# Moving the preparation of two stages across block borders in a two-layer transformer kernel

## Chip, cores and metric

One core of a Trainium2 chip runs the whole program. The metric is device time in microseconds, the median of several executions; the profile is of one more execution. Engines are written as the profile writes them: PE (TensorE), DVE (VectorE), ACT (ScalarE), POOL (GpSimd) and SP (the queue that issues the DMAs).

## What is computed

The input is x, 4 sequences of 512 tokens with 256 features. Two layers follow, each an attention and a feed-forward part, each part behind a layer norm with per-sequence modulation and in front of a gated residual. Cut to what matters here:

```python
# layer 0, feed-forward: a small recurrent "thought" per sequence
thought = layer_norm(h)[:, -1, :] @ agg_w + agg_b
for _ in range(4):
    t = gelu(layer_norm(thought) @ d1_w + d1_b)
    thought = thought + (t @ d2_w + d2_b)
x = x + gb * layer_norm(h + sigmoid(h @ gate_w + gate_b) * (thought @ bc_w + bc_b))
# layer 1, attention, 16 heads of 128: scores against five channel rolls of q, mixed by w_mix
h = layer_norm(x) * (1 + ca) + sa
x = x + ga * (attention(h) @ wo.T + bo)          # "last residual"
# layer 1, feed-forward with ternary weights
h = layer_norm(x) * (1 + cb) + sb                # "features"
gate, up = split(h @ ternary(w_gate_up))
x = x + gb * (rms_norm(silu(gate) * up) @ ternary(w_proj))   # "net"
```

## The kernel before, in words

Work is ordered by hand. Each engine has its own instruction stream in each *block*; a block ends when all engines are done with it, and then one barrier for the block and one more for each call of `sems` (line 88, barrier in line 95) are passed before the next block's first instruction. Seven blocks run one after the other (`build`, line 2222): input and first norm; 16 head pairs of layer 0's attention; `residual_features`; `middle`; `shifted_attention`; a block of five phases (`transpose_ternary`, `statistics`, `add_attention1`, `normalise`, `to_features`); and `ffn1` with `store`.

`middle` (line 1014) holds the thought chain (line 1279): four serial steps of small PE, ACT and DVE operations, beside which PE computes the gate and POOL adds a bias to one batch of x each (line 1479). After it come the output norm, the transposes to feature order, and for each batch b the norms of q and k by way of Gram matrices: `products`, `totals`, `spread` on PE, `times_h` and `mean_squares` on DVE, `rrms` (line 1509) on POOL, `copy_spread` on ACT. Meanwhile SP loads the first head's weights (line 1070).

`shifted_attention` (line 1532) loops over 16 heads and in each over 4 batches, 64 units u. The first head's weights are made ready at its start: DVE mixes five roll matrices into one (L1913 to L1918) and scales it (L1822), PE multiplies Wq by it (`mix`), DVE copies (L1829), ACT and POOL split the result in a high and a low part (L1762, L1935), and POOL zeroes `acc` (L1968). Then v, q and k of unit 0 are projected and the unit loop begins with its scores (L1680). In each unit PE runs: scores, output projection of the unit before, q and k of the next, transposes of the probabilities, v of the next, attend. DVE runs: low part of the last output (L1879), masked scores and their scaled minimum (L1889, L1893, ACT's exponential waits for it), the sums into `acc` (L1856), in batch 2 a comparison of ternary weights (L1865 to L1873), q and k out (L1837, L1846), and a copy of the second half of the transposed probabilities (L1911), for which attend waits. POOL runs: v of the next unit (L1943), in batch 0 the low part of Wo, in batch 2 that of the next head's Wq and Wk, in batch 3 four ternary steps (L1954).

The sixth block adds the residual on DVE (L1983, L1986) with a bias from POOL (L1993), takes statistics (L295, L298), normalises on ACT (L332), transposes to features (L357), modulates (L368, L382), splits (L386, L378, L396), and transposes the ternary weights (48 transposes L2022, ACT copies L2029). `ffn1` (line 2032) runs 32 units n of (batch, eighth of the hidden layer): PE projects gate and up (L2065, L2066), ACT takes the sigmoid (L2114), DVE makes silu and h (L2149, L2154), ACT the high part and the squares (L2119, L2121), DVE the low part (L2161), POOL sums the squares (L2185), and PE projects out three units behind (L2086, L2087). PE may project unit n only once DVE has h of unit n-2:

```python
        def project(n):
            b, f = units[n]
            reach(pe, s_h, n - 1)
```

A waiting instruction holds back all that is behind it in its engine's stream.

## Time and profile before

| | us |
|---|---|
| median of 3 executions | 1782.48 |
| lowest, highest | 1781.38, 1783.04 |
| the profiled execution, its own time | 1781.59 |
| its span, first to last instruction | 1779.6 |
| mean granted PE clock | 0.964 |

| engine | busy us | share of the span |
|---|---|---|
| PE | 1644.2 | 92% |
| DVE | 1128.9 | 63% |
| ACT | 750.5 | 42% |
| POOL | 724.5 | 41% |

A timeline row is: start in us from the span's start, duration in us, engine, line, operation, output and inputs, how many such instructions in a row were merged, and in brackets the idle time before with what released the engine. The duration of a merged row is that of all of them together. In the windows, the granted clock is 1.00 at 2.4 GHz and 0.50 at 1.2 GHz.

### The profile page before, as it was taken

What the parts mean: (1) busy time and instruction counts of PE and PEld (TensorE: products, weight loads), DVE (VectorE), ACT (ScalarE), POOL (GpSimd) and SP (SyncE); (2) the same over time, 40 slices, a digit from 0 to 9 for tenths busy, and PEclk for the clock granted to TensorE, in tenths of its full rate; (3) what the DMA queues carried; (4) which work ended last, traced back from release to release, by engine and by line L of the source; (5) the groups of instructions that cost most, each with busy time, mean ns of one, the idle gap of its engine ahead of it and who ended that gap; (6) DMA issues with size and microseconds to landing.
All of it is one profiled execution on the core that took longest, in us unless ns stands there. A gap on an engine that the chain in (4) does not pass through costs nothing. (4 is left out here: it accounts for less than half of the span.)

```text
span 1779.6 us, 38326 instructions
## 1 busy us (share of the span) xinstructions
PE 1644.2 (92%) x13186; PEld 1422.5 (80%) x13186; DVE 1128.9 (63%) x2921; ACT 750.5 (42%) x1615; POOL 724.5 (41%) x668
## 2 busy tenths in 40 slices
PE   4799999999999999968679999999999999996697
PEld 1599999999999999854458888888888888885586
DVE  4456665655665565664646666666666666667676
ACT  3333343433334434344424444444444444443454
POOL 2255555555555555543522222222222222225455
PEclk8699999999999999989889999999999999998799
DMA  4200000000000000020001111111111111110001
GB/s 158 112 21 20 19 19 19 19 19 19 19 19 19 19 19 19 4 67 1 20 19 44 44 43 44 46 44 46 43 43 43 43 43 43 43 29 13 0 13 36
DMA packets 41827, 60.19 MB, mean 34 GB/s; under 512 B 6024, under 2 KB 32428, under 8 KB 41520
## 3 DMA queue, kind: packets, MB, share of 16 engines
q1 hardware_dynamic: 41776, 59.54, 11.4%
q8 instruction: 29, 0.48, 0.1%
q14 instruction: 22, 0.18, 0.0%
HBM read 40.64 MB, written 2.10 MB: 24 GB/s over the span
## 5 line engine op out<-in xcount | busy, mean ns | idle before, releaser
L1943 POOL TENSOR_TENSOR c_v<-c_v_raw,c_wv_and_bv 128x512 f32<-128x512 f32 x64 | 81.1, 1267 | 499.3 <-ACT c_v_raw L1772 499.3
L1790 ACT ACTIVATE c_probs<-c_masked_scores,c_minus_max_scaled,rrms 128x256 f32<-128x256 f32 x256 | 150.9, 591 | 102.2 <-DVE c_minus_max_scaled L1893 102.2
L1879 DVE TENSOR_TENSOR c_attnT_lo<-c_ps,c_attnT_hi 128x512 fp32r<-128x512 f32 x64 | 44.2, 691 | 194.1 <-ACT c_attnT_hi L1806 194.1
L103 PE MATMUL a_ps<-a_w_hi,hTh 128*128 128x256 f32 x512 | 149.8, 293 | 8.1 <-POOL a_w_lo L718 8.1
L105 PE MATMUL a_ps<-a_w_hi,hTl 128*128 128x256 f32 x512 | 143.0, 279 | 0.0
L104 PE MATMUL a_ps<-a_w_lo,hTh 128*128 128x256 f32 x512 | 142.9, 279 | 0.0
L643 DVE TENSOR_TENSOR a_k<-a_ps,a_sig_kv 128x512 f32<-128x512 f32 x64 | 44.2, 691 | 148.5 <-ACT a_sig_kv L597 148.5
L597 ACT ACTIVATE a_sig_kv<-a_ps 128x512 f32<-128x512 f32 x128 | 76.6, 598 | 131.4 <-PE a_ps L105 131.4
L1668 PE MATMUL c_ps<-c_wv_and_bv,hTf 128*128 128x128 f32 x1024 | 126.2, 277 | 0.0
L1680 PE MATMUL c_ps<-c_kT_wrapped,c_qT 128*64 128x256 f32 x1024 | 124.6, 385 | 1.4 <-DVE c_kT_wrapped L1846 1.4
L1668 PEld LDWEIGHTS c_ps<-c_wv_and_bv,hTf 128*128 128x128 f32 x1024 | 120.7, 194 | 0.0
L1856 DVE SCALAR_TENSOR_TENSOR acc<-c_ps,c_row_sum_recip,acc 128x256 f32<-128x256 f32 x256 | 111.7, 477 | 7.8 <-PE c_ps L105 1.1
L735 POOL TENSOR_TENSOR a_y_lo<-hTf,a_y_hi 128x512 fp32r<-128x512 f32 x64 | 82.8, 1294 | 81.0 <-ACT a_y_hi L627 80.9
L746 POOL TENSOR_TENSOR a_qT_decayed<-hTf,a_decays 128x512 f32<-128x512 f32 x64 | 81.6, 1275 | 80.9 <-DVE hTf L651 80.9
L658 DVE TENSOR_TENSOR hTf<-a_ps,masks 128x512 f32<-128x512 f32 x128 | 82.5, 686 | 50.4 <-PE a_ps L522 50.4
L103 PEld LDWEIGHTS a_ps<-a_w_hi,hTh 128*128 128x128 f32 x512 | 97.3, 190 | 16.4 <-POOL a_w_lo L718 8.8
L741 POOL TENSOR_TENSOR a_k_decayed<-a_k,a_decays 128x512 f32<-128x512 f32 x64 | 66.6, 1041 | 87.4 <-DVE a_k L643 78.5
L105 PE MATMUL c_ps<-hTh,c_w_lo 128*128 128x512 f32 x256 | 101.7, 397 | 0.0
L103 PE MATMUL c_ps<-hTh,c_w_hi 128*128 128x512 f32 x256 | 101.3, 396 | 0.0
L104 PE MATMUL c_ps<-hTl,c_w_hi 128*128 128x512 f32 x256 | 101.1, 395 | 0.0
L105 PE MATMUL a_ps<-hTh,a_w_lo 128*128 128x512 f32 x256 | 100.8, 394 | 0.0
L103 PE MATMUL a_ps<-hTh,a_w_hi 128*128 128x512 f32 x256 | 100.8, 394 | 0.0
(327 smaller groups left out, 5043.2 us busy)
## 6 DMA issues: line engine op xcount, KB each, us to landing
w_landing<-in_w SPq DMA_DIRECT2D x16, 512.0 KB, 3.2
c_v_from_half<-c_v SPq DMA_DIRECT2D x64, 128.0 KB, 2.2
then_keys_norm_and_first<-in_w SPq DMA_DIRECT2D x16, 384.0 KB, 3.0
c_v_from_half<-c_v SPq DMA_DIRECT2D x64, 96.0 KB, 2.2
then_keys_norm_and_first<-in_wqk SPq DMA_DIRECT2D x2, 2056.0 KB, 9.8
BR<-in_wmod SPq DMA_DIRECT2D x2, 1536.0 KB, 9.8
then_keys_norm_and_first<-in_w_ffn SPq DMA_DIRECT2D x16, 192.0 KB, 2.4
wo_landing<-in_wo SPq DMA_DIRECT2D x16, 128.5 KB, 2.1
```

The lines of the kernel that those rows point to most:

```text
L103: pe.matmul(out, lh, rh, start=start, stop=False)
L104: pe.matmul(out, lh, rl, start=False, stop=False)
L105: return pe.matmul(out, ll, rh, start=False, stop=stop)
L597: act.activation(skv[:, 2 * i:2 * i + 2, :].rearrange("p t n -> p (t n)"), ps[:, bkv + i, :], ACT.Sigmoid).then_inc(s_sigkv, 1)
L658: ins = dve.tensor_tensor(s[:].rearrange("p (c i) -> p c i", c=T), ps[:, bsc + i, :].rearrange("p (c i) -> p c i", c=T), bcast(mk[:, i * P ...
L735: pool.tensor_tensor(yl[:], y, yh[:].bitcast(F32), ALU.subtract).then_inc(s_yl, 1)
L746: pool.tensor_tensor(qs[:, b % 2, :].rearrange("p (c i) -> p c i", c=T), q.rearrange("p (c i) -> p c i", c=T), bcast(dec[:, 0:P], 1, T), A ...
L1668: mm = pe.matmul(ps[:, bpv, t * P:(t + 1) * P], hTf[:, kt, c], wvb[:, kt * P:(kt + 1) * P], start=kt == 0, stop=kt == KT - 1)
L1680: mm = pe.matmul(score_tile(t)[r:r + HALF], qT[:, n:n + HALF], kx[:, n:n + KEYS], start=True, stop=True)
L1790: act.activation(pr[:, t, :], Sm[:, t, :], ACT.Exp, bias=nmq[:, t:t + 1], scale=rr[:, 2, b * T + t:b * T + t + 1], accum_out=den[:, b % 2, ...
L1856: ins = dve.scalar_tensor_tensor(d, ps[:, bo + t // 2, (t % 2) * D:(t % 2 + 1) * D], rd[:, b % 2, t:t + 1], d, ALU.mult, ALU.add)
L1943: pool.tensor_tensor(v[:, b % 2], v0[:], bcast(wvb[:, D:D + P], 1, T), ALU.add).then_inc(s_v, 1)
```

## The change

Two parts. First, `middle` now also prepares the first head of `shifted_attention`: the mix weights are loaded one block earlier (first DMA of `residual_features`), DVE mixes the roll matrices in the gaps of the thought chain, PE's `mix` sits between `totals(2)` and `products(3, 1)`, ACT and POOL make the high and low parts, and POOL zeroes `acc` there. The buffers and six semaphores live across the border, allocated in `build` by two more calls of `sems`. `shifted_attention` starts with q and k of unit 0, then v. Second, the sixth block is gone. Its residual for batches 0 to 2, the bias of all four batches, and the zeroing of `sqacc` go to POOL's stream in the last head; the rest (ternary transposes, statistics, norm, features, and the residual of batch 3) goes into `ffn1`, batch 0 ahead of its units, batches 1 to 3 between units 0 and 13. `ffn1` calls `sems` twice. In `ffn1` the output products share two banks of PSUM in place of four, and the sum of squares is a product with one column in place of 128.

```diff
     def _(sp):
+        sp.dma_start(g["mix_w"][:, 0, :], a["w_mix"][0].partition_broadcast(P)).then_inc(g["s_mix_w"], 16)
...
     def _(sp):
-        land, oland, cols1, mixw, tland = g["first1"]
+        land, oland, cols1, tland = g["first1"]
         sp.wait_ge(s_G, 2)
         sp.dma_start(land[:, 0:3 * D], a["w1"][0]).then_inc(s_first, 16)
         sp.dma_start(land[:, 3 * D:], a["rows1"][0].partition_broadcast(P)).then_inc(s_first, 16)
         sp.dma_start(oland[:], a["wo1"][0]).then_inc(s_first, 16)
         sp.dma_start(cols1[:], a["cols1"]).then_inc(s_first, 16)
-        sp.dma_start(mixw[:], a["w_mix"][0].partition_broadcast(P)).then_inc(s_first, 16)
         sp.dma_start(tland[:].rearrange("p g n -> p (g n)"), a["w_ffn1"][0]).then_inc(s_first, 16)
-        sp.wait_ge(s_first, 96)
+        sp.wait_ge(s_first, 80)
...
+        def mix():
+            pe.wait_ge(s_n, 3 * T)
+            pe.wait_ge(s_rolls, 1)
+            for kt in range(KT):
+                pe.matmul(ps[:, ba, kt * P:(kt + 1) * P], first_land[:, kt * P:(kt + 1) * P], rolls, start=True, stop=True)
+            pe.matmul(ps[:, ba, D:D + 1], rolls, first_cols[:, 1, 0:1], start=True, stop=True).then_inc(s_mix, 1)
...
@@ -1242,6 +1254,7 @@
         spread(0)
         products(3, 0)
         totals(2)
+        mix()
         products(3, 1)
...
+        def mix_rolls(*which):
+            for i in which:
...
+                if i == 0:
+                    dve.wait_ge(g["s_mix_w"], 16)
+                    dve.tensor_scalar(negw, mixw, -1.0, None, ALU.mult).then_inc(s_roll, 1)
+                elif i == 1:
+                    dve.tensor_scalar(roll[:], cn[:, CP:CP + P], negw[:, 0:1], None, ALU.mult).then_inc(s_roll, 1)
+                else:
+                    dve.scalar_tensor_tensor(roll[:], cn[:, CP + (i - 1) * P:CP + i * P], negw[:, i - 1:i], roll[:],
+                                             ALU.mult, ALU.add).then_inc(s_roll, 1)
...
         for k in range(K_STEPS):
             norm(k + 2, 3, 4, ps[0:B, brow, 0:D])
+            mix_rolls(*((0, 1), (2, 3), (4, 5), ())[k])
             dve.wait_ge(s_tra, k + 1)
...
         times_h(1, 2, 3)
+        dve.wait_ge(s_first, 80)
+        dve.scalar_tensor_tensor(rolls, roll[:], first_cols[:, 0, 0:1], first_land[:, 3 * D + P:3 * D + 2 * P], ALU.mult,
+                                 ALU.mult).then_inc(s_rolls, 1)
         times_h(2, 0)
...
+        def first_head_key():
+            act.wait_ge(s_first, 80)
+            act.copy(gwh[:, 1, :], first_land[:, D:2 * D]).then_inc(s_whi, 1)
+            act.copy(bqk[:, 1:2], first_cols[:, 2, 0:1]).then_inc(s_bqk, 1)
+
+        def first_head_query():
+            act.wait_ge(s_mix, 1)
+            act.copy(wqm, ps[:, ba, 0:D]).then_inc(s_mixed, 1)
+            act.copy(gwh[:, 0, :], ps[:, ba, 0:D]).then_inc(s_whi, 1)
+            act.copy(bqk[:, 0:1], ps[:, ba, D:D + 1]).then_inc(s_bqk, 1)
...
         copy_spread(0)
+        first_head_key()
         copy_totals(2)
         copy_spread(1)
         copy_totals(3)
+        first_head_query()
         copy_spread(2)
...
-        for b in range(B):
-            rrms(b)
+        rrms(0)
+        pool.wait_ge(s_tb, B * KT)
+        pool.memset(acc[:], 0.0).then_inc(s_zacc, 1)
+        pool.wait_ge(s_whi, 1)
+        pool.tensor_tensor(gwl[:, 1, :], first_land[:, D:2 * D], gwh[:, 1, :].bitcast(F32), ALU.subtract).then_inc(s_w, 1)
+        rrms(1)
+        rrms(2)
+        pool.wait_ge(s_mixed, 1)
+        pool.wait_ge(s_whi, 2)
+        pool.tensor_tensor(gwl[:, 0, :], wqm, gwh[:, 0, :].bitcast(F32), ALU.subtract).then_inc(s_w, 1)
+        rrms(3)
...
             reach(sp, s_w, 2 * h)
+            reach(sp, s_wv, h)
             sp.dma_start(land[:, 0:3 * D], a["w1"][h]).then_inc(s_wl, 16)
...
-        mix(0)
-        project_v(0, 0, 0)
         project(0, 0, 0, bpq, 0, s_pq, s_q)
         project(0, 0, 0, bpk, 1, s_pk, s_k)
+        project_v(0, 0, 0)
         over(nc.tensor, N, lambda h: [step(h, b) for b in range(B)])
         project_out(N - 1, 4 * N - 1)
...
         stage_v(0)
-        stage(0)
         v_raw(0)
         over(nc.scalar, N, lambda h: [step(h, b) for b in range(B)])
...
-        dve.tensor_scalar(negw[:], mixw[:], -1.0, None, ALU.mult).then_inc(s_roll, 1)
-        dve.wait_ge(s_roll, 1)
-        dve.tensor_scalar(roll[:], cn[:, CP:CP + P], negw[:, 0:1], None, ALU.mult).then_inc(s_roll, 1)
-        for i in range(1, len(CH_SHIFTS)):
-            dve.wait_ge(s_roll, i + 1)
-            dve.scalar_tensor_tensor(roll[:], cn[:, CP + i * P:CP + (i + 1) * P], negw[:, i:i + 1], roll[:],
-                                     ALU.mult, ALU.add).then_inc(s_roll, 1)
-        dve.wait_ge(s_roll, len(CH_SHIFTS) + 1)
-        scale_rolls(0)
-        mixed(0)
         q_out(0, 0, 0)
         k_out(0, 0)
-        dve.wait_ge(s_zacc, 1)
         over(nc.vector, N, lambda h: [step(h, b) for b in range(B)])
         y_low(4 * N - 1)
...
-        pool.memset(acc[:], 0.0).then_inc(s_zacc, 1)
-        stage(0)
+            if is_last(h, N):
+                if b == 0:
+                    pool.memset(g["sqacc"][:], 0.0).then_inc(s_zsq, 1)
+                for i in ((0,), (1, 2), (3,), ())[b]:
+                    add_bias(i)
+                if b:
+                    residual(b - 1)
+
+        def add_bias(b):
+            t = slice(b * T, (b + 1) * T)
+            pool.tensor_tensor(x[:, t, :], x[:, t, :], bcast(BR[:, 4, b, :], 1, T), ALU.add).then_inc(s_xb, 1)
+
+        def residual(b):
+            t = slice(b * T, (b + 1) * T)
+            reach(pool, s_acc, 2 * (4 * (N - 1) + b + 1))
+            pool.tensor_tensor(acc[:, t, :], acc[:, t, :], bcast(BR[:, 3, b, :], 1, T), ALU.mult).then_inc(s_xg, 1)
+            pool.wait_ge(s_xg, b + 1)
+            pool.wait_ge(s_xb, b + 1)
+            pool.tensor_tensor(x[:, t, :], x[:, t, :], acc[:, t, :], ALU.add).then_inc(s_xx, 1)
+
         v_out(0, 0)
...
-
 def ffn1(nc, g, ctx, block):
 
...
-    hTh, hTl, wguT, wpT, acc, sqacc = g["hTh"], g["hTl"], g["wguT"], g["wpT"], g["acc"], g["sqacc"]
...
-    sq = sb("squares", [P, 2, S])
+    sq = g["rb"][:, 0:2 * S].rearrange("p (i n) -> p i n", i=2)
...
+    bout, bft, bss = 4, 6, 6
...
+        def to_features(b):
+            pe.wait_ge(s_xn, (b + 1) * T)
+            reach(pe, s_ha, b)
+            reach(pe, s_hd, b)
+            if b == B - 1:
+                pe.wait_ge(s_ve, 1)
+            for k in range(KT):
+                for t in range(T):
+                    mm = pe.transpose(ps[:, bft + k, t * P:(t + 1) * P], acc[:, b * T + t, k * P:(k + 1) * P],
+                                      cn[:, CI:CI + P])
+                mm.then_inc(s_tr, 1)
...
+            if f == 0:
+                pe.wait_ge(s_th, b + 1)
+                pe.wait_ge(s_tl, b + 1)
             reach(pe, s_h, n - 1)
...
+            reach(pe, s_ha, min(b + 3, B))
             for t in range(T):
-                mm = pe.matmul(ps[:, 4 + t, D:D + P], sqacc[:, (b * T + t) * P:(b * T + t + 1) * P],
-                               g["const"][:, CO:CO + P], start=True, stop=True)
+                mm = pe.matmul(ps[:, bss, t:t + 1], sqacc[:, (b * T + t) * P:(b * T + t + 1) * P],
+                               cn[:, CO:CO + 1], start=True, stop=True)
...
             if f == 0:
-                reach(pe, s_ve, b)
+                reach(pe, s_acca, b)
+                reach(pe, s_acc, b)
...
+                pe.matmul(out_tile(t), hi[:, n % SLOTS, c], wpT[:, f, :], start=f == 0 and t % 2 == 0, stop=False,
+                          skip_group_check=True)
...
+        pe.wait_ge(s_id, 1)
+        ternary(0, 1, 2, 3, 4, 5)
+        to_features(0)
+        pe.wait_ge(s_ca, 2)
+        pe.wait_ge(s_cd, 2)
         for n in range(len(units) + 2):
             if n < len(units):
                 project(n)
+            if n == 1:
+                to_features(1)
+                pe.wait_ge(s_ca, 4)
+            if n == 5:
+                to_features(2)
+            if n == 12:
+                to_features(3)
             if n > 2 and units[n - 3][1] < NF - 1:
                 project_out(n - 3)
...
             act.wait_ge(s_out, NF * (b + 1))
-            act.copy(acc[:, b * T:b * T + 2, :], ps[:, 4:6, 0:D]).then_inc(s_acca, 1)
-
+            act.copy(acc[:, b * T:b * T + 2, :].rearrange("p t n -> p (t n)"), ps[:, bout, :]).then_inc(s_acca, 1)
...
+        ternary(0)
+        ternary(2)
+        normalise(0)
+        ternary(4)
+        modulate(0)
+        high(0)
+        ternary(5)
+        normalise(1)
         for n in range(len(units) + 1):
             if n < len(units):
                 act.wait_ge(s_gu, 2 * n + 1)
@@ -2121,18 +2214,66 @@
                 act.activation(sq[:, m % 2, :], hh[:, m % 2, :], ACT.Square).then_inc(s_sq, 1)
                 if m % NF == 0 and m:
                     sum_out(m // NF - 1)
+                if m in (1, 2):
+                    normalise(2, 2 * (m - 1), 2 * m)
+                if m in (0, 4, 11):
+                    modulate((0, 4, 11).index(m) + 1)
+                if m in (1, 5, 12):
+                    high((1, 5, 12).index(m) + 1)
+                if m in (6, 7):
+                    normalise(3, 2 * (m - 6), 2 * (m - 5))
         sum_out(B - 1)
 
...
+        dve.tensor_copy(identb[:], cn[:, CI:CI + P]).then_inc(s_id, 1)
+        statistics(0)
+        ternary(1)
+        ternary(3)
+        statistics(1)
+        modulate(0)
+        low(0)
+        statistics(2)
 
...
+            if n in (1, 5, 12):
+                modulate((1, 5, 12).index(n) + 1)
+            if n == 2:
+                gain(B - 1)
+            if n == 3:
+                residual(B - 1)
+            if n == 4:
+                dve.wait_ge(s_xr, 1)
+                statistics(B - 1)
...
+        for b in range(B - 1):
+            scales(b)
         for n, (b, f) in enumerate(units):
             d = sqacc[:, b * S:(b + 1) * S]
             pool.wait_ge(s_sq, n + 1)
             reach(pool, s_sqa, n)
             pool.tensor_tensor(d, d, sq[:, n % 2, :], ALU.add).then_inc(s_sqa, 1)
+            if n in (2, 6, 13):
+                low((2, 6, 13).index(n) + 1)
+            if n == 4:
+                scales(B - 1)
```

In `ffn1`, ACT copies the lots 0, 2, 4 and 5 of ternary transposes and DVE the lots 1 and 3; the new `statistics`, `modulate`, `low`, `gain` and `scales` there issue the instructions that their namesakes issued in the sixth block (`scales` two on POOL instead of four).

## Rows read from the trace of the kernel before

**Rows 1.** Windows by stage: length, busy us of PE, PEld, DVE, ACT, POOL, clock, DMA.

```profile
1625.00:1668.00 43.00, 12.52 (x80) 11.25 (x80) 34.91 (x53) 16.77 (x26) 29.29 (x22) 0.61 0.00 1
...
1690.00:1710.00 20.00, 19.55 (x117) 16.94 (x116) 14.22 (x24) 12.01 (x21) 9.60 (x9) 1.00 0.00 1
```

**Rows 2.** Timeline, second block's start: start us, duration us, engine, line, operation, count.

```profile
911.50 3.51 POOL L1968 MEMSET acc<- 128x4096 f32 x1 [3.00 <-POOLq L95]
...
911.54 3.49 DVE L1913 TENSOR_SCALAR c_w_mix_negated<-then_keys_norm_and_first 128x5 f32<-128x5 f32 x1 [5.10 <-PEq L95]
...
915.39 1.51 DVE L1918 SCALAR_TENSOR_TENSOR c_roll_mix<-const,c_w_mix_negated,c_roll_mix 128x128 f32<-128x128 f32 x4
...
926.17 1.95 PE L1680 MATMUL c_ps<-c_kT_wrapped,c_qT 128*64 128x256 f32 x16 [1.38 <-DVE c_kT_wrapped L1846]
```

**Rows 3.** Timeline: first norm of residual_features (ACT), then the thought chain's first step.

```profile
770.25 2.07 ACT L941 ACTIVATE acc<-x,k_minus_mean_rstd,k_rstd 128x256 f32<-128x256 f32 x4 [2.52 <-POOL k_minus_mean_rstd L993]
...
806.11 2.35 POOL L1479 TENSOR_TENSOR x<-x,BR 128x1024 f32<-128x1024 f32 x1 [0.59 <-DVE acc L1270]
...
808.72 0.19 DVE L1282 COPY t_geluT<-t_ps 128x32 f32<-128x32 f32 x1 [2.10 <-PE t_ps L1130]
```

**Rows 4.** Timeline of the thought chain's block, its tail.

```profile
892.09 1.22 DVE L1334 TENSOR_TENSOR hTl<-hTf,hTh 128x1024 fp32r<-128x1024 f32 x1
...
893.89 1.05 PE L1211 MATMUL t_ps<-const,rrms 128*128 128x128 f32 x8
```

**Rows 5.** Windows around the border, columns as in rows 1.

```profile
910.00:912.00 2.00, 0.00 (x0) 0.00 (x0) 0.46 (x1) 0.51 (x2) 0.51 (x1) 0.79 0.00 0
...
920.00:922.00 2.00, 2.00 (x13) 2.00 (x12) 0.00 (x0) 0.24 (x3) 1.25 (x2) 0.65 0.00 0
```

**Rows 6.** Timeline of the last head, by engine.

```profile
1609.05 1.95 PE L1668 MATMUL c_ps<-c_wv_and_bv,hTf 128*128 128x128 f32 x16
...
1582.60 0.92 POOL L1954 TENSOR_TENSOR c_t_magnitudes<-c_t_magnitudes,c_t_bf 128x384 bf16<-128x384 bf16 x1
...
1600.96 1.27 POOL L1943 TENSOR_TENSOR c_v<-c_v_raw,c_wv_and_bv 128x512 f32<-128x512 f32 x1 [8.80 <-ACT c_v_raw L1772]
...
1611.70 1.27 POOL L1943 TENSOR_TENSOR c_v<-c_v_raw,c_wv_and_bv 128x512 f32<-128x512 f32 x1 [9.47 <-ACT c_v_raw L1772]
...
1582.70 0.83 DVE L1893 TENSOR_TENSOR c_minus_max_scaled<-c_minus_max,rrms 128x2 f32<-128x2 f32 x1
...
1610.55 0.68 DVE L1911 COPY c_probsT<-c_ps 128x512 f32<-128x512 f32 x1
...
1624.01 1.85 DVE L1856 SCALAR_TENSOR_TENSOR acc<-c_ps,c_row_sum_recip,acc 128x256 f32<-128x256 f32 x4 [1.13 <-PE c_ps L105]
```

**Rows 7.** Timeline of the sixth block and the first product after it.

```profile
1656.61 2.35 POOL L396 TENSOR_TENSOR hTl<-hTf,hTh 128x1024 fp32r<-128x1024 f32 x1 [3.58 <-DVE hTh L386]
...
1629.42 5.30 PE L2022 MATMUL q_ps<-q_identity_bf,then_keys_norm_and_first 128*128 128x128 bf16 x48 [4.80 <-DVE q_identity_bf L2014]
...
1632.31 3.78 ACT L2029 CAST wguT<-q_ps 128x1024 fp32r<-128x1024 bf16 x4
...
1642.10 2.08 ACT L332 ACTIVATE acc<-x,n_minus_mean_rstd,n_rstd 128x256 f32<-128x256 f32 x4 [6.01 <-POOL n_minus_mean_rstd L325]
...
1635.99 1.41 DVE L295 BATCH_NORM_STATS2 n_stats<-x 128x6 f32<-128x256 f32 x4
...
1668.56 0.77 PE L2065 MATMUL e_ps<-hTh,wguT 128*128 128x512 f32 x1 [9.37 <-PEq L95]
```

**Rows 8.** Timeline of DVE in the network's units.

```profile
1695.20 0.69 DVE L2154 TENSOR_TENSOR e_h<-e_ps,e_silu 128x512 f32<-128x512 f32 x1
```

**Rows 9.** Waits from 1668 to 1775 us: waiter, releaser, us in total, times, longest.

```profile
DVE e_h_lo L2161 <- ACT e_h_hi L2119: 17.1, 29, 1.4
...
PE e_ps L2086 <- DVE e_mean_eps L2134: 2.0, 3, 0.8
```

**Rows 10.** Barriers of line 95 on POOL from 1664 to 1669 us.

```profile
L95 POOLq EVENT_SEMAPHORE  x10: 17/17/17, 1666.7 to 1668.4; - x10
```

More of the change, by code:

```diff
@@ L2050, in ffn1 @@
     x, BR = g["x"], g["BR"]
-    s_gu, s_sig, s_gg, s_h, s_hi, s_lo, s_sq, s_sqa, s_z, s_out, s_acca, s_acc, s_ss, s_ve, s_rs, s_sc, s_x = sems(
-        nc, ctx, *["e_" + n for n in "gu sig gg h hi lo sq sqa z out acc_act acc_dve ss ve rs sc x".split()])
+    s_gu, s_sig, s_gg, s_h, s_hi, s_lo, s_sq, s_sqa, s_out, s_acca, s_acc, s_ss, s_ve, s_rs, s_sc, s_x = sems(
+        nc, ctx, *["e_" + n for n in "gu sig gg h hi lo sq sqa out acc_act acc_dve ss ve rs sc x".split()])
+    s_id, s_tt, s_ca, s_cd, s_xg, s_xr, s_st, s_mv, s_vl, s_ng, s_rl, s_nm, s_xn, s_tr, s_ha, s_hd, s_th, s_tl = sems(
+        nc, ctx, *["f_" + n for n in (
+            "identity ternary_transposed ternary_act ternary_dve gained residual stats meanvar var_eps minus_mean rstd "
+            "minus_mean_rstd normed transposed h_act h_dve h_hi h_lo").split()])
@@ L2053, in ffn1 @@
     g["x_ready"] = lambda b: (s_x, b + 1)
     units = [(b, f) for b in range(B) for f in range(NF)]
+    bout, bft, bss = 4, 6, 6
+    wq = g["ternary"].rearrange("p g n -> p (g n)")
+    o = R * D
+    lots = [(wguT[:, kt, i * 1024:(i + 1) * 1024],
+             [wq[:, (8 * i + r) * D + kt * P:(8 * i + r) * D + (kt + 1) * P] for r in range(8)])
+            for i in range(R // 8) for kt in range(KT)]
+    lots += [(wpT[:, 4 * i:4 * i + 4, :].rearrange("p f n -> p (f n)"),
+              [wq[:, o + r * HID + f * P:o + r * HID + (f + 1) * P] for f in range(4 * i, 4 * i + 4) for r in range(KT)])
+             for i in range(2)]
@@ L2056, in _, with lot_bank, tiles, cols @@
+    by_act = (0, 2, 4, 5)
+    def lot_bank(n):
+        return ps[:, n if n < 4 else bout + n - 4, :].bitcast(BF16)
+    def tiles(b):
+        return slice(b * T, (b + 1) * T)
+    def cols(b):
+        return slice(b * S, (b + 1) * S)
+    def out_tile(t):
+        return ps[:, bout + t // 2, (t % 2) * D:(t % 2 + 1) * D]
     @block.tensor
     def _(pe):
+        def ternary(*which):
+            for n in which:
+                for j, src in enumerate(lots[n][1]):
+                    mm = pe.transpose(lot_bank(n)[:, j * P:(j + 1) * P], src, identb[:])
+                mm.then_inc(s_tt, 1)
+        def to_features(b):
[9 more added lines that the diff above has]
+                mm.then_inc(s_tr, 1)
@@ L2107, in sum_out, with ternary, normalise, modulate @@
             act.wait_ge(s_out, NF * (b + 1))
-            act.copy(acc[:, b * T:b * T + 2, :], ps[:, 4:6, 0:D]).then_inc(s_acca, 1)
+            act.copy(acc[:, b * T:b * T + 2, :].rearrange("p t n -> p (t n)"), ps[:, bout, :]).then_inc(s_acca, 1)
+        def ternary(n):
+            act.wait_ge(s_tt, n + 1)
+            act.copy(lots[n][0], lot_bank(n)).then_inc(s_ca, 1)
+        def normalise(b, first=0, last=T):
+            act.wait_ge(s_nm, b + 1)
+            for t in range(b * T + first, b * T + last):
+                act.activation(acc[:, t, :], x[:, t, :], ACT.Identity, bias=nm[:, t:t + 1],
+                               scale=rl[:, t:t + 1]).then_inc(s_xn, 1)
+        def modulate(b):
+            act.wait_ge(s_tr, b * KT + 1)
+            act.activation(hTf[:, 0, cols(b)], ps[:, bft, :], ACT.Identity,
+                           bias=modT[:, 12, b:b + 1], scale=modT[:, 14, b:b + 1]).then_inc(s_ha, 1)
+        def high(b):
+            act.wait_ge(s_ha, b + 1)
+            act.wait_ge(s_hd, b + 1)
+            act.copy(hTh[:, :, cols(b)], hTf[:, :, cols(b)]).then_inc(s_th, 1)
+        ternary(0)
[6 more added lines that the diff above has]
+        normalise(1)
         for n in range(len(units) + 1):
@@ L2230, in build @@
              "acc": sb("acc", [P, NT, D]), "sqacc": sb("sqacc", [P, TOK]),
-             "bcT": sb("bcT", [P, KT, B]), "rrms": sb("rrms", [P, 3, NT])}
+             "bcT": sb("bcT", [P, KT, B]), "rrms": sb("rrms", [P, 3, NT]),
+             "roll": sb("roll_mix", [P, P]), "mix_w": sb("mix_weights", [P, 2, len(CH_SHIFTS)]),
+             "gate_w_then_mixed": sb("gate_w_then_mixed", [P, KT, D]),
+             "gate_w": [sb("gate_w_then_wqk_" + n, [P, KT, D], F32R) for n in ("hi", "lo")]}
+        names = "rolls_scaled mix_products w_mixed bq_bk_staged w_hi_done w_staged".split()
+        g["s_first_head"] = sems(nc, ctx, *["c_" + n for n in names])
+        g["s_mix_w"], = sems(nc, ctx, "mix_w_landed")
         shared = sb("wqk_then_keys_norm_and_first1", [P, 2 * H1 * (D + 1)])
```

159 lines of the change are left out of this document (77 added, 82 removed).

## The prediction

> **What bounds the kernel now.** I first read the windows by stage. In the network PE is busy 19.55 of 20 us, but in the 43 us between the last head and the network it works 12.5 us [rows 1], and the second block starts with 14.7 us before its first scores [rows 2]. The reader is to see that PE bounds the loops, and that it waits in these two places. Both are serial preparations between blocks, so their ends, not their busy times, set the time. I then read the timelines of both [rows 2, 7]; then the places to which work moves [rows 3, 4, 6, 8]; last the waits and barriers [rows 9, 10]. All sums are against the profiled execution, 1781.59 us (span 1779.6 and 2.0 around it), 0.9 under the median of 1782.48.
>
> **A lock between DVE and POOL.** Rows show it, and it prices most of this change. DVE's negation of five numbers took 3.49 us and ended with POOL's memset [rows 2]. A product of two columns, L1893, took 0.83 us and ended when POOL's ternary step did [rows 6]. What reads PSUM I take as free of it. So a DVE instruction that works in SBUF alone, started behind a POOL instruction, waits out what is left of it.
>
> **Second block's start.** Before, from the first instruction at 911.5 to the first scores at 926.17 passed 14.7 us [rows 2]. Gone from this path: memset, roll mixing, `mix`, copies and split. Left are PE's 12 products of 512 columns for q and k, and v. The clock fell to 0.50 at about 911.2 and came back at about 921.4, some 4 us after PE took up work [rows 5]. At 1.2 GHz 512 columns take 0.43 us, at 2.4 GHz 0.21. So I take 8 products slow, 4 fast and a little to start: 4.5 us, then v in 1.95 us [rows 6]. Scores come 6.5 us after the start: gain **8.2 us**. (With a fast clock throughout it would be 9.7.) ACT's copy of v, POOL's addition and the three DMAs of its halves follow v. Until the first attend they have scores 1.95 [rows 2], 12 products 2.6, transposes 1.05 [rows 4] and the next v 1.95, 7.5 us; I take them as hidden.
>
> **`middle`, where this goes.** On SP the mix-weights DMA now stands ahead of gate_w and the eleven loads behind it. ACT splits gate_w and then waits 2.52 us to start its norm [rows 3]; one issue more is hidden in that, and the others are wanted only in the next block: nothing. Thought chain: POOL's bias runs from 806.11 to 808.46, DVE's next chain copy is due at 808.72 [rows 3]. The mixing falls just behind the bias, each roll costs 0.38 us [rows 2], so of two instructions (0.45 us in the first step, 0.76 in the next two) all but 0.26 is exposed: 0.2+0.5+0.5 = **1.2 us**; nothing if they need not wait. PE's `mix`: half of the eight 128-column products that take 1.05 us [rows 4], with two of one column, on a PE without gaps there: **0.7 us**. POOL's memset, 3.51 us [rows 2], starts when batch 3's features are transposed, some 2.4 us ahead of DVE's split of them at 892.09 [rows 4], and would hold that by 1.1 us, of which some **0.5 us** reach PE (bounds 0 and 1.1). ACT's and POOL's splits fall in their waits, and the wait for ACT in front of `rrms(1)` ends before its `spread` is due. Sum 2.4 us.
> A rule speaks to the last term: the Trainium skill, SBUF — State Buffer, section Who interferes with whom, says that a VectorE instruction with two SBUF inputs contends with a GpSimd instruction that reads SBUF and not with one that only writes it. The held row was a one-input instruction, so no row contradicts it; by the rule the 0.5 us would be 0.
>
> **Last head.** POOL gets a memset of 1.8 us, four biases and three residuals of two instructions: ten of 2.35 us, as L396 of the same size [rows 7]. From v of unit 62, at 1600.96 [rows 6], POOL's stream is: v 1.3, two biases and a residual 9.4, v of 63 just when its input is ready, at 1611.7 [rows 6], 1.3, bias and residual 7.1, ternary steps 3.8, residual 4.7: end 1628.5 at least, against DVE's last sum, 1625.86 [rows 6]. In the same time DVE's L1893 (twice a unit) and, in unit 62, the ternary comparison wait for the lock. Unit 61: 0.6 us reaches attend. Unit 62: DVE has no slack, since its copy for attend ends at 1611.23 as attend reaches it [rows 6]; two or three holds less what they overlap, 4 us. Unit 63: 1 to 2 us. So E, the end of the block's last instruction, is about 1631.5: 1625.9 and 5.6 for these holds, and for POOL 1628.5 and 3 of waits for DVE. **+5.6 us** (bounds 2.7, POOL's stream alone, and 8).
>
> **The sixth block against the new head of `ffn1`.** Before: from 1625.86 to the first network product at 1668.56 [rows 7], 42.7 us. Five phase barriers took 1.7 us [rows 10]. After, from the block's first instruction S = E+1.1: DVE's cast and four statistics of 0.35 us with their aggregates, 2.4; POOL's power and product, until 4.0; four normalisations 2.1, until 6.0 (ACT has put lots 0 and 2 before it, 0.95 us each, the second ready at 3.0 as 48 transposes take 5.3); eight transposes, slow, and their modulation until 9.0, ACT's high part about 1.0 (as a lot of its size), DVE's low part 1.22 [rows 4, 7]: first product at S+11.5. So 12.6 us: **-30.1 us**. The lots of transposes and DVE's two copies lie beside this.
>
> **Units of the network.** From the first product, 1668.56, to h of unit 8, 1695.89, 27.3 us [rows 7, 8]. DVE there waits 0.6 us a unit for ACT's high part (17.1 us in 29 units) [rows 9] and starts the next as soon as it can, while PE is busy 19.55 of 20 us [rows 1]: neither has room. DVE gets in units 1 to 5: two modulations 0.7 (as h [rows 8], same size out of PSUM), gain and residual 1.2 each (as the split [rows 4]), statistics 2.3: 6.1 us, all in series. ACT's norm of batch 1 and its table load (1.3) make the first sigmoid 0.9 late; its norm and high parts and POOL's low part (2.35, lock) delay h by some 1.1: together **+8.1**. Behind unit 8 I add 1.5 for batch 3, and take off 2.0 for the three waits of the output product for the mean, which the new banks remove [rows 9]. Loop **+7.6 us**; bounds: 1.1 (PE's three transpositions of 1.05 alone, less 2.0) and 14.8 (all 16.8 us moved to DVE and ACT in series, less 2.0).
>
> **End.** Three more `sems` calls are given back at the end, at 1.7/4 = 0.43 us from first to next [rows 10]: **+1.3 us**.
>
> Sum: -8.2+2.4+5.6-30.1+7.6+1.3 = -21.4. Of 1781.6 that is 1760.2; against the median **1761.0**.
>
> **Rivals.** (a) *The moved work comes back whole.* For it: neither PE nor the chain of DVE and ACT has room. Against: that DVE waits 0.6 us a unit for ACT, so work of the two can overlap. It is the upper bound of the loop, 7.2 more: 1768. (b) *It hides.* The last head costs only POOL's stream (2.9 less) and the loop only PE's transposes (6.5 less): 1752. For it: PSUM is double, PE three units ahead. Against: PE may run only two units ahead of DVE's h. (c) *Slower than before: the lock.* Each of the ten long POOL instructions in the last head and the three low parts in the units holds DVE in full on attend's or h's path: 13 x 2.35 = 30.6, of which 7 is in my sum: 1784.6. It decides if over nine tenths of these holds reach PE. The same page of the Trainium skill gives the rule that speaks for this: whichever of the two starts first holds the port pair for its whole instruction and the other fully blocks. The rows agree [rows 2, 6]; against (c) is that only L1893 and the comparison in a unit are of that kind, and that unit 61 has slack. (d) *The start gains nothing*, since v, now behind k, is late with its DMAs and the first attend waits: +8.2, 1769. Against: the 7.5 us until the first attend.
>
> **How the numbers follow.** Forecast 0.63, (a) 0.15, (b) 0.14, (c) 0.03, (d) 0.05. No change is told from a measurement within about 0.2%, 3.6 us. The forecast's own terms go wrong by 3 for the last head, 3 for the loop, 1.5 for the clock at the start, 1.2 and 0.5 in `middle`, 1 for the head of `ffn1`: together about 7 up or down, 1754 to 1768. The range reaches to (b) and (a): 1751 to 1770. Faster 0.96, within 0.2% 0.01, slower 0.03.
>
> **What would show it.** The span from the second block's first instruction to its first scores: 6.5 us. L1893 in the last head: some of 1.5 to 2.5 us; the last sum of the attention about 5 us later against the unit loop's start than before. First network product 12 to 13 us behind the attention's last instruction. h of unit 8 35 us after the first product. The chain copies of L1282 0.2 to 0.5 us later in three thought steps. Wrong, if the first scores come over 10 us after the start, or if h of unit 8 needs over 42 us, or PE's clock falls between units.

## The result, and the profile after

Before: 1782.56 us (median of 4 runs, 1781.38 to 1783.04). After: 1772.54 us (1770.67 to 1776.62). The ratio is 0.9949, 95% interval 0.9937 to 0.9961: the change gains 0.5%. The forecast was 1761.0 with a range of 1751 to 1770, so the gain was under half of the 21.4 us that I had said, and the median lies 2.5 us outside the range. The execution shown here took 1776.62 us (span 1774.9), the longest of the four; a second one of the same kernel, profiled in the first experiment, 1773.66 (span 1771.9).

I read all three traces by the same landmarks and took the length of each stretch; "again" is the second execution of the changed kernel, and where the difference has two numbers they are those of the two executions. The stretches fill the span, so their differences add up to that of the spans (-4.7 and -7.7 us).

| stretch | before | after | again | difference | forecast |
|---|---|---|---|---|---|
| start to the third unit of the first attention | 93.1 | 94.7 | 94.7 | +1.5 | 0 |
| from there to `middle`'s first product | 702.9 | 710.5 | 710.5 | **+7.6** | 0 |
| `middle`, first to last product | 113.4 | 115.8 | 115.9 | +2.4 to 2.5 | +2.4 |
| from there to the second block's first scores | 16.8 | 8.2 | 8.2 | -8.6 | -8.2 |
| 61 units, until the last head's second | 665.2 | 665.4 | 665.4 | +0.2 | 0 |
| rest of the last head, until DVE's last sum | 34.5 | 42.9 | 40.0 | +8.4, +5.6 | +5.6 |
| until the first network product | 42.7 | 11.5 | 11.5 | -31.2 | -30.1 |
| until DVE's last sum of the network | 100.8 | 113.8 | 113.4 | **+13.0, +12.6** | +7.6 |
| the rest | 10.2 | 12.2 | 12.2 | +2.0 | +1.3 |

Two stretches hold most of the miss, the first attention and the network; in the execution shown the last head adds 2.8 us. No line of the diff touches the first attention. The +1.5 in the first row isn't the change: this landmark lay between 92.1 and 94.7 us in all profiled executions, of kernels of both sides.

**The two places where the gain was expected.** Timeline of the changed kernel, second block's start:

```profile
923.06 0.51 ACT L1804 COPY c_wv_and_bv<-then_keys_norm_and_first 128x384 f32<-128x384 f32 x1 [1.50 <-PEq L95]
923.08 0.76 PE L103 MATMUL c_ps<-hTh,gate_w_then_wqk_hi 128*128 128x512 f32 x1 [2.15 <-PEq L95]
...
927.25 1.95 PE L1717 MATMUL c_ps<-c_wv_and_bv,hTf 128*128 128x128 f32 x16
...
929.12 1.08 PE L1729 MATMUL c_ps<-c_kT_wrapped,c_qT 128*64 128x256 f32 x8
```

Against [rows 2], from the first instruction to the first scores pass 6.1 us and not 14.7; I had said 6.5. PE begins with the products themselves, and the first six of them run at the slow clock and not eight. Timeline, last sum of the attention to the first network product:

```profile
1636.89 0.47 DVE L1903 SCALAR_TENSOR_TENSOR acc<-c_ps,c_row_sum_recip,acc 128x256 f32<-128x256 f32 x1
1638.34 0.23 DVE L2269 CAST e_identity_bf<-const 128x128 bf16<-128x128 f32 x1 [0.97 <-PEq L95]
...
1642.20 2.08 ACT L2182 ACTIVATE acc<-x,e_minus_mean_rstd,e_rstd 128x256 f32<-128x256 f32 x4 [0.40 <-POOL e_minus_mean_rstd L2335]
...
1646.37 1.04 ACT L2193 CAST hTh<-hTf 128x1024 fp32r<-128x1024 f32 x1 [0.52 <-DVE hTf L2261]
...
1647.44 1.23 DVE L2266 TENSOR_TENSOR hTl<-hTf,hTh 128x1024 fp32r<-128x1024 f32 x1 [1.17 <-ACT hTh L2193]
...
1648.82 0.76 PE L2114 MATMUL e_ps<-hTh,wguT 128*128 128x512 f32 x1 [3.39 <-DVE hTl L2266]
```

Against [rows 7]: 11.5 us where there were 42.7. The links of the chain follow each other as the forecast laid them; the transposes with their modulation took 2.0 us (1644.28 to 1646.27) where I had put 3.0.

**The first attention.** One weight buffer's products of the changed kernel (min/median/max ns):

```profile
L103 PE MATMUL a_ps<-a_w_hi,hTh x432: 277/283/388, 120.6 to 698.1; 128*128 128x256 f32 x144
...
L105 PE MATMUL a_ps<-a_w_hi,hTl x432: 274/283/288, 121.0 to 698.3; 128*128 128x256 f32 x144
```

and of the kernel before:

```profile
L105 PE MATMUL a_ps<-a_w_hi,hTl x436: 276/276/287, 119.9 to 699.8; 128*128 128x256 f32 x146
...
L103 PE MATMUL a_ps<-a_w_hi,hTh x436: 276/276/385, 120.0 to 699.9; 128*128 128x256 f32 x146
```

The median duration grows by 7 ns. A unit has 24 such products with a slice of the weights held still (these and those of `a_w_lo`), on an engine that is busy without a gap. From the start of one to the start of the next pass 0.120 us and not 0.113 in the median, and 5 ns more in the mean; 24 times that is 0.12 us. A unit of the loop took 10.720 us before and takes 10.845 now (mean of 56): 0.125 times some 61 units is the 7.6 us.

**The last head.** Timelines of POOL and of DVE, unit 62:

```profile
1609.99 2.41 POOL L2018 TENSOR_TENSOR acc<-acc,BR 128x1024 f32<-128x1024 f32 x1
1612.48 2.35 POOL L2021 TENSOR_TENSOR x<-x,acc 128x1024 f32<-128x1024 f32 x1
1614.89 1.26 POOL L1979 TENSOR_TENSOR c_v<-c_v_raw,c_wv_and_bv 128x512 f32<-128x512 f32 x1
1616.11 2.34 POOL L2013 TENSOR_TENSOR x<-x,BR 128x1024 f32<-128x1024 f32 x1
```

```profile
1611.75 0.54 DVE L1912 TENSOR_REDUCE c_t_group_sums<-c_t_magnitudes 128x6 f32<-128x384 bf16 x1
...
1612.53 2.33 DVE L1916 TENSOR_SCALAR c_t_scales<-c_t_scales 128x6 bf16<-128x6 bf16 x1
1614.90 1.28 DVE L1918 TENSOR_SCALAR c_t_thresholds<-c_t_scales 128x6 f32<-128x6 bf16 x1
1616.21 2.65 DVE L1920 TENSOR_TENSOR c_t_magnitudes<-c_t_magnitudes,c_t_thresholds 128x384 bf16<-128x384 bf16 x1
```

Six numbers per partition take 2.33 us: each of the last three DVE instructions starts a moment behind one of POOL and ends 0.03 us behind it, or, in L1920, 0.41 us behind it, which is much of its own work. The reduction, L1912, starts in the middle of POOL's product and isn't held. The Trainium skill (SBUF — State Buffer, Who interferes with whom) says the same of both: a tensor_scalar can take the shared ports, a tensor_reduce never does on this chip; the trace agrees. In the second execution the same instructions went

```profile
1615.11 0.17 DVE L1918 TENSOR_SCALAR c_t_thresholds<-c_t_scales 128x6 f32<-128x6 bf16 x1
1615.31 1.50 DVE L1920 TENSOR_TENSOR c_t_magnitudes<-c_t_magnitudes,c_t_thresholds 128x384 bf16<-128x384 bf16 x1
```

beside

```profile
1615.14 1.26 POOL L1979 TENSOR_TENSOR c_v<-c_v_raw,c_wv_and_bv 128x512 f32<-128x512 f32 x1
```

Here DVE came to the ports 0.03 us ahead of POOL; in the first execution POOL was ahead by 0.01. The order at that moment decides over 2.3 us of DVE's time (1.28 + 2.65 against 0.17 + 1.50), and over as much of PE's, as its waits for L1958 show, first and second execution:

```profile
1621.35 0.79 PE L1768 MATMUL c_ps<-c_probsT,c_v 128*128 128x128 f32 x2 [6.71 <-DVE c_probsT L1958]
```

```profile
1619.30 0.80 PE L1768 MATMUL c_ps<-c_probsT,c_v 128*128 128x128 f32 x2 [4.42 <-DVE c_probsT L1958]
```

So it is mostly this race that lies between +8.4 and +5.6. It came out the same way each time that the order did: of the eleven profiled executions with these additions in the last head, POOL was first in two (the other with 256 unused bytes, below), and unit 62 took 19.0 us; DVE was first in nine, and it took 16.7 to 16.8. The remaining 0.5 us goes with PE's clock, which was 0.57 over the 8 us from 1618 in the first execution and 0.79 over the 8 us from 1616 in the second. In windows (columns as in [rows 1]):

```profile
1618.00:1626.00 8.00, 4.65 (x22) 3.76 (x24) 3.98 (x8) 0.59 (x1) 7.76 (x6) 0.57 0.07 15
```

```profile
1616.00:1624.00 8.00, 4.70 (x28) 3.77 (x28) 4.31 (x13) 0.58 (x1) 7.92 (x5) 0.79 0.15 33
```

**The network's units.** DVE in units 2 and 3, then in unit 14, and POOL beside units 2 and 14:

```profile
1661.89 2.35 DVE L2243 TENSOR_TENSOR acc<-acc,BR 128x1024 f32<-128x1024 f32 x1
...
1666.93 2.31 DVE L2247 TENSOR_TENSOR x<-x,acc 128x1024 f32<-128x1024 f32 x1
...
1704.27 2.53 DVE L2282 SCALAR_TENSOR_TENSOR acc<-acc,e_rrms,BR 128x256 f32<-128x256 f32 x1
1706.73 1.77 DVE L2302 TENSOR_TENSOR e_h_lo<-e_h,e_h_hi 128x512 fp32r<-128x512 f32 x1
```

```profile
1661.86 1.30 POOL L2348 TENSOR_TENSOR sqacc<-sqacc,then_keys_norm_and_first 128x512 f32<-128x512 f32 x1 [2.28 <-ACT then_keys_norm_and_first L2214]
...
1704.12 2.41 POOL L2339 TENSOR_TENSOR hTl<-hTf,hTh 128x1024 fp32r<-128x1024 f32 x1
```

Gain and residual (L2243, L2247) take 2.35 and 2.31 us and not 1.22, since ACT's square releases POOL's sum at about the moment at which DVE comes to them (1661.86 and 1661.89). In unit 14 POOL's low part, and the sum behind it, hold a scaling that takes 0.48 us elsewhere and h's low part (0.69). The waits from 1649 to 1775 us (in total, times, longest) show what became of [rows 9]:

```profile
DVE e_h_lo L2302 <- ACT e_h_hi L2212: 16.7, 28, 1.2
...
PE e_ps L2114 <- DVE e_h L2295: 7.2, 7, 2.4
```

DVE's waits for ACT are as they were, since the new work stands behind them and not in them. PE waited 2.0 us for the mean and 0.5 us for h before; now it waits 7.2 us for h.

### The profile page after: what moved, and what is told of

Its sections match the earlier page's. It is cut to its first block and busy times, and to the rows that moved or that the text cites. A ratio compares the mean times of both kernels' runs of the same rounds, so it can differ in the third digit from the quotient of the medians.

```text
span 1774.9 us, 38318 instructions
## 1 busy us (share of the span) xinstructions
PE 1659.6 (94%) x13186; PEld 1435.5 (81%) x13186; DVE 1127.9 (64%) x2918; ACT 752.4 (42%) x1618; POOL 732.3 (41%) x667
## 5 line engine op out<-in xcount | busy, mean ns | idle before, releaser
L1768 PE MATMUL c_ps<-c_probsT,c_v 128*128 128x128 f32 x512 | 101.1, 279 | 7.0 <-DVE c_probsT L1958 7.0
L103 PE MATMUL c_ps<-hTh,gate_w_then_wqk_hi 128*128 128x512 f32 x256 | 102.2, 399 | 2.1 <-PEq L95 2.1
L105 PE MATMUL c_ps<-hTh,gate_w_then_wqk_lo 128*128 128x512 f32 x256 | 101.9, 398 | 0.0
L104 PE MATMUL c_ps<-hTl,gate_w_then_wqk_hi 128*128 128x512 f32 x256 | 101.6, 397 | 0.0
L104 PE MATMUL a_ps<-hTl,a_w_hi 128*128 128x512 f32 x256 | 100.7, 394 | 0.0
```

The lines of the kernel that those rows point to most:

```text
L103: pe.matmul(out, lh, rh, start=start, stop=False)
L104: pe.matmul(out, lh, rl, start=False, stop=False)
L105: return pe.matmul(out, ll, rh, start=False, stop=stop)
L1768: mm = pe.matmul(out[:, tiles, r], values[:, b % 2, j, :], pT[:, slots, r], start=j == 0 and values is v, stop=j == T - 1, skip_group_chec ...
```

## The experiments

The kernel before, run beside each call, had medians of 1782.75, 1783.23 and 1783.03 us, and 1781.89 in one run.

**The changed kernel again**, no edit.

> The changed kernel once more. Theory A (the first block's attention loop is slower in every execution of the changed program): a unit of that loop takes 10.84 us as in its first profile, against 10.715 before, the block after it starts some 9 us later than before, and the median stays 1770 to 1774. Theory B (that one execution was disturbed): the unit takes 10.715 us again, and the median falls to about 1763 to 1765.

1773.06 us (ratio 0.9946, interval 0.9932 to 0.9959), a unit 10.846 us. Theory A holds: in all five profiled executions with the changed kernel's layout (this, the first, and three kernels below) a unit took 10.845 or 10.846 us.

**Buffers moved, kernel before (`before_moved`) and changed kernel (`after_moved`).** The change keeps 6720 bytes more in place from the start (the roll matrix, mix weights, `gate_w` and its two halves: 512 + 64 + 3 x 2048), so the first attention's own buffers lie higher by as much. In `before_moved` (1680 floats; 368 in `after_moved`):

```diff
+                ("unused0", 1680),
                 ("w0_landing", 1024 + P + 2),
                 ("wo0_landing", D + 1),
-                ("masks0", 2 * P + 1))]
+                ("masks0", 2 * P + 1))][1:]
```

> The kernel before, with 6720 bytes of unused buffer ahead of the first attention's buffers, which puts its weights, keys and values at the addresses that they have in the changed kernel; nothing else differs. Theory A1 (the addresses slow the 24 products of a unit that hold slices of the weights): a unit takes 10.84 us, and the whole is 7 to 8 us longer, 1790. Theory A2 (it is something else: how the instructions lie, or the execution): unit 10.715 us, 1782.5.

> The changed kernel with 1472 bytes unused ahead of the first attention's buffers, so that they lie a round 8192 bytes above where they were before. A1: unit 10.715 us, and 7 us off, 1765. A2: unit 10.84 us, no change.

1790.28 us (ratio 1.0038, 1.0024 to 1.0052) with a unit of 10.845, and 1766.12 us (0.9906, 0.9891 to 0.9921) with 10.725. An unused buffer alone makes the old kernel 7.5 us slower, and another makes the new one 6.9 us faster. A1 is shown: where the buffers lie sets the pace of this loop.

**Which places are good.** The changed kernel with 64, 256, 512, 1024, 192 and 128 unused bytes.

> The changed kernel with 64 bytes unused ahead of the first attention's buffers, so that its weights lie 6784 bytes above where they were before (a multiple of 128, 6720 was one of 64). If what slows the 24 products is the place within 128 bytes, a unit takes 10.72 us as before; if it is a larger pattern of addresses, it stays at 10.845 us or takes a third value.

> The changed kernel with 256 bytes unused ahead of the first attention's buffers. 64 bytes gave 10.823 us for a unit, 0 gave 10.845, 1472 gave 10.725. If the cost falls step by step with the distance, a unit takes 10.75 to 10.80 us; if only a place congruent with the old one helps, 10.82 to 10.85.

> As after_pad256 with 512 bytes. Step by step: 10.72 to 10.78 us for a unit. A pattern of 512 bytes: 10.845 us, as with 0.

> As after_pad256 with 1024 bytes. Step by step: 10.72 to 10.75 us. A pattern of 512 or 1024 bytes: 10.845 us.

> The changed kernel with 192 bytes unused ahead of the first attention's buffers. Keys, values, gates and y then begin at multiples of 256 bytes, as they did before; in the changed kernel they begin 64 bytes past one. If the place within 256 bytes is what counts, a unit takes 10.72 us and the whole 1766 us; if a larger pattern counts, 10.80 to 10.845 us and 1773.

> As after_pad192 with 128 bytes (the buffers begin 192 bytes past a multiple of 256). If only multiples of 256 are good: 10.82 to 10.85 us for a unit. If 128 is the pattern: 10.845 us exactly as with 0, 256, 512 and 1024.

All but the 192 bytes were executed once; that is enough for a unit's mean, which agreed within 0.001 us between the executions of one layout, and not for the total. A unit took 10.823 us with 64 bytes, 10.846, 10.846 and 10.846 with 256, 512 and 1024, 10.845 with 128, and **10.715 with 192**. So it is the place within 256 bytes, and neither a larger pattern nor the distance. With 192 bytes keys, values, gates and y begin at multiples of 256, as before the change (k at 194560; at 201280, 64 bytes past a multiple, after it). The weights do not: they begin 224 bytes past a multiple in all three good layouts (the kernel before, and the changed one with 192 and with 1472 bytes), and 32 past one in the changed kernel. The runs thus show which layouts are good, and not that a multiple of 256 is good for every buffer. The whole took 1764.56 us (ratio 0.99, 0.9884 to 0.9917). The same products as above, with 192 bytes:

```profile
L105 PE MATMUL a_ps<-a_w_hi,hTl x436: 276/276/286, 119.9 to 699.5; 128*128 128x256 f32 x146
...
L103 PE MATMUL a_ps<-a_w_hi,hTh x435: 276/276/388, 120.0 to 699.3; 128*128 128x256 f32 x145
```

**Which buffers**, in the kernel before, one execution each: the unused bytes behind the weights (`weights_kept`), the weights behind all else (`weights_moved`), or the bytes ahead of `k` (`moved_from_k`). In `weights_kept`:

```diff
     wl = sb("w_lo", [P, 1024], F32R)
+    sb("unused", [P, 1680])
     dec = sb("decays", [P, P + 2])
```

> The kernel before, with the 6720 unused bytes behind the first attention's weights: they stay where they were, its keys, values, gates and y move as in before_moved. If the weights' addresses are what counts, a unit takes 10.72 us; if it is another buffer's place (a write of DVE, ACT or POOL beside the products), 10.845 us.

> The kernel before with only the weights' two buffers put behind all others, at the place within 256 bytes that they have in the changed kernel; every other buffer stays. weights_kept, the opposite, gave 10.818 us. If the weights have no part, 10.72 us; if they have the rest, 10.74 to 10.75; if either group alone is enough, 10.82.

> The kernel before with keys, values, states, gates and y moved by 6720 bytes, and weights, decays and q kept. If the culprit is among those that were moved here, 10.818 us for a unit, as weights_kept; if it is among decays, the output's weights and q, 10.72 us.

A unit took 10.818, 10.857 and 10.758 us. My reading that the weights' place alone is the cause fell with the first: either group out of place is enough for most of the loss or all of it. The third is between the two values that I had given: the 24 products are 3 ns longer there, the twelve of the output's weights 3 ns shorter. Which accesses meet in the memory stays open.

**Biases out of the last head (`early_biases`).**

```diff
             if is_last(h, N):
-                if b == 0:
-                    pool.memset(g["sqacc"][:], 0.0).then_inc(s_zsq, 1)
-                for i in ((0,), (1, 2), (3,), ())[b]:
-                    add_bias(i)
                 if b:
                     residual(b - 1)
+            elif isinstance(h, int):
+                add_bias(b)
+                if b == B - 1:
+                    pool.memset(g["sqacc"][:], 0.0).then_inc(s_zsq, 1)
```

> The changed kernel with the four bias additions on POOL (2.35 us each) and the memset moved from the last head to the first one, one in each unit. Theory L (the last head is long since POOL's stream and the holds between POOL and DVE sit in it): the last head, 8.4 us longer than before, gives back 4 to 6 us; the first head gets no longer, as DVE has slack there. Rival (the residuals alone are enough to hold it): under 2 us back.

1769.49 us (0.9923, 0.991 to 0.9937), last head 36.5 us against 40.0: 3.6 us back, and the 61 units before it are 0.4 us longer (665.8), so the first head hides most of it, not all. It is just under my 4 to 6 and well over the rival's 2. Of the 2.0 us that remain over the kernel before, 1.7 lie in unit 62, where the product L1940 is still held (1.74 us where it takes 0.16 alone). DVE in unit 62:

```profile
1610.88 0.54 DVE L1912 TENSOR_REDUCE c_t_group_sums<-c_t_magnitudes 128x6 f32<-128x384 bf16 x1
1611.45 0.17 DVE L1914 TENSOR_SCALAR c_t_scales<-c_t_group_sums 128x6 bf16<-128x6 f32 x1
1611.66 0.17 DVE L1916 TENSOR_SCALAR c_t_scales<-c_t_scales 128x6 bf16<-128x6 bf16 x1
1611.87 0.17 DVE L1918 TENSOR_SCALAR c_t_thresholds<-c_t_scales 128x6 f32<-128x6 bf16 x1
1612.08 0.56 DVE L1920 TENSOR_TENSOR c_t_magnitudes<-c_t_magnitudes,c_t_thresholds 128x384 bf16<-128x384 bf16 x1
```

The three held instructions take 0.90 us and not 6.26, with nothing changed on DVE.

**DVE's added work in the wait for ACT (`in_gap`), and POOL's low parts on DVE too (`spread`).**

`in_gap` moves the whole block of conditions on `n`. `spread` moves it too, puts gain and residual one unit and the statistics three units later, and gives DVE the low parts:

```diff
+            if n in (1, 5, 12):
+                modulate((1, 5, 12).index(n) + 1)
+            if n in (2, 6, 13):
+                low((2, 6, 13).index(n) + 1)
+            if n == 3:
+                gain(B - 1)
+            if n == 4:
+                residual(B - 1)
+            if n == 7:
+                dve.wait_ge(s_xr, 1)
+                statistics(B - 1)
             dve.wait_ge(s_hi, n + 1)
             reach(dve, s_out, n - SLOTS + 1)
...
-            if n in (1, 5, 12):
-                modulate((1, 5, 12).index(n) + 1)
...
```

> The changed kernel with DVE's added work in the network's units (modulations, gain, residual, statistics) put ahead of the low part of h, where DVE waits for ACT's high part and POOL has no instruction running, and not behind it, where POOL's sum of squares has just begun. Theory L (the loop is long by holds of POOL on DVE and by work in series): gain and residual take 1.2 us and not 2.3, 0.6 to 0.8 us of each piece goes into the wait; first product to last sum 106 to 108 us against 113.4 to 113.8: 1766. Rival (PE's transpositions and the chain behind h set it): under 2 us back.

> As in_gap, and the low parts of batches 1 to 3 on DVE (1.2 us each, in the wait) and no longer on POOL (2.4 us each, with DVE held), statistics and norm of batch 3 three units later. Theory L: 2 to 3 us less than in_gap, first product to last sum 104 to 106 us. Rival (POOL's holds cost nothing, DVE's own work counts): 1 to 3 us more than in_gap.

`in_gap` took 1773.36 us (0.9948, 0.9933 to 0.9963). From the first product to the last sum passed 111.5 us in the execution that was profiled: 2 back where I had expected 6, and nothing back in the median, which is no lower than the changed kernel's (1773.06). Three of its executions took 1768.6 to 1771.0 us, with a mean granted clock of 0.967 to 0.971, and three 1775.8 to 1776.1, with 0.964 to 0.965; the profiled one is the shortest, and why the others are longer stays open. `spread` took 1765.09 us (0.9912, 0.9899 to 0.9926), and the stretch 106.9 us: 4.6 less than in `in_gap`, where I had expected 2 to 3 less and the rival more. Timeline of DVE in `in_gap`:

```profile
1654.27 1.22 DVE L2243 TENSOR_TENSOR acc<-acc,BR 128x1024 f32<-128x1024 f32 x1
...
1657.72 3.32 DVE L2247 TENSOR_TENSOR x<-x,acc 128x1024 f32<-128x1024 f32 x1
1660.96 1.77 DVE L2311 TENSOR_TENSOR e_h_lo<-e_h,e_h_hi 128x512 fp32r<-128x512 f32 x1
```

and in `spread`:

```profile
1658.37 1.22 DVE L2243 TENSOR_TENSOR acc<-acc,BR 128x1024 f32<-128x1024 f32 x1
...
1661.49 1.22 DVE L2247 TENSOR_TENSOR x<-x,acc 128x1024 f32<-128x1024 f32 x1
```

The gain found POOL idle and took 1.22 us. The residual, moved ahead by the same rule, now starts 0.16 us behind POOL's low part (1657.56, 2.40 us) and takes 3.32, more than in the changed kernel. With POOL's long instructions gone from the units, each takes its own time. (In `spread` they also stand a unit later, and no run separates the two.) All of it together gives back 6.5 to 6.9 of the 12.6 to 13.0 us; 6.1 remain, which I take for the moved work itself and have not tested.

**All three (`best1`)**: `spread`, `early_biases` and the 1472 bytes.

> spread with the biases of the last head moved to the first one and the first attention's weights at the good addresses (1472 bytes on). If the three causes add: 1773 - 7 - 3.6 - 8 = 1754. If the clock or the last head takes some back: up to 1758.

1755.10 us, ratio 0.9845 (0.9832 to 0.9858): 28 us under the kernel before and 18 under the changed one. The forecast of this run, 1754, was the sum of the three gains, so they add to within 1.1 us; by the runs above 192 bytes would do for the 1472, which was not run.

## Why the prediction was wrong

- **Second block's start: right** in mechanism, and in size here (-8.6 for -8.2). The size moves with the clock: in the three kernels with 64, 192 and 1472 unused bytes this stretch took 9.4 to 9.6 us and `middle` 113.8 to 114.0, since the clock fell and rose later against the border. The two together took 123.4 to 123.5 us there and 124.0 here. v and its DMAs behind k delayed nothing, as the first unit took 9.3 us before and after: rival (d) is out.
- **`middle`: the number came out (+2.4) by luck, its terms not.** The thought chain: the negation did wait out POOL's bias and so did both pairs of rolls,

```profile
815.15 1.94 DVE L1296 TENSOR_SCALAR mix_weights<-mix_weights 128x5 f32<-128x5 f32 x1
...
822.29 2.43 DVE L1300 SCALAR_TENSOR_TENSOR roll_mix<-const,mix_weights,roll_mix 128x128 f32<-128x128 f32 x2
```

  but only about 0.5 us of it reached PE, not 1.2: the last three steps of the chain took 0.13 to 0.17 us more each. `mix` cost the 0.7. The memset cost nothing: DVE's low part ran at full speed inside it,

```profile
902.16 1.22 DVE L1360 TENSOR_TENSOR hTl<-hTf,hTh 128x1024 fp32r<-128x1024 f32 x1
```

```profile
899.79 3.53 POOL L1571 MEMSET acc<- 128x4096 f32 x1 [3.34 <-PE t_ps L1171]
```

  as the Trainium skill (SBUF — State Buffer, Who interferes with whom) has it for a DVE instruction with two inputs in SBUF beside a POOL instruction that only writes there, and against my 0.5. That leaves 1.2 us, and it goes with PE's clock, which was 0.90 over this stretch before and 0.87 after. At a like clock the change costs less than I had said: at 0.87 the old `middle` took 115.0 us (`before_moved`) against 115.8, and at 0.89 the new one took 113.9 (with 192 bytes) against 113.4 at 0.90. Over all profiles the stretch took 113.8 to 115.9 us with the new `middle` and 113.4 to 115.2 with the old one.
- **Last head: the number right (+5.6) in the second execution, past the upper bound of 8 (+8.4) in the first.** The lock is the mechanism, but the places were others, and the sum is in part luck. Unit 62 took 5.9 us more in the second execution and 8.2 in the first, where I had put 4; units 61 and 63, for which I had put 0.6 and 1 to 2, took 0.1 more and between 0.4 less and 0.1 more. L1893 (now L1940) was held for 1.88 us in unit 61, where 0.1 us of it reached PE, and for 1.62 in unit 62; most fell on the comparison's three steps L1916 to L1920, each of which met a POOL instruction of its own.
- **Sixth block: right** (-31.2 for -30.1, the transposes and their modulation 1.0 shorter than I had put).
- **Units: the step that failed among those I had worked out.** +13.0 and +12.6 for +7.6, near rival (a), in which all comes back whole. Until h of unit 8 it was +9.7 for +8.1: "gain and residual 1.2 each (as the split)" was taken from a row without POOL beside it; they took 2.35 and 2.31. Behind unit 8 it was +3.3 for -0.5: the low part of batch 3 and the sum behind it held DVE in unit 14 (3.1 us), and the 2.0 us of PE's waits for the mean brought nothing, since DVE sets the pace there.
- **First attention: a step that was missing.** +7.6 us that no part of the sum or rival could hold, as I had asked only what the change does to instructions, and not what it does to the places of other buffers. Without it the result is 1764.56 us (measured with the 192 bytes), inside the range and 3.6 above the forecast.
- **End: +2.0 for +1.3.** From DVE's last instruction to the span's end it was +1.3, as said; 0.7 more lie between the last sum and there, on PE's last eight products, and they come from its clock: it fell at 1762.2 us, ahead of them, and they took 1.83 us; in the four kernels above in which it fell behind them (`early_biases`, `in_gap`, `spread`, `best1`) they took 1.02 us, and the 0.7 was gone.

## What to carry to other kernels

A buffer that becomes permanent moves all that is allocated after it: compare the start addresses of the hot loops' buffers too, and if a loop that the diff doesn't touch gets slower, test with a few unused bytes before looking for waits. Cost an instruction by a row in which its neighbour on the shared ports is as busy as it will be, and look for what both engines are released by: work placed right behind a common release meets the other engine every time. When serial preparation is folded into a saturated loop, put it into the engine's existing waits, and check what the other engine starts there: here the waits alone gave back 2 us of 13, and 4.6 more came with POOL's long instructions out of the way.
